# A graph-attention layer: edge codes turned by VectorE in place of TensorE

### What is the reference?

```python
h   = maximum(layernorm(x), 0)
Wh  = h @ W.T
s1, s2 = Wh @ a[:128], Wh @ a[128:]
e   = leaky_relu(s1[:, None] + s2[None, :], 0.2)
e   = where(adj == 0, -1e9, e)
out = x + softmax(e, axis=1) @ Wh
```

### What does the change do?

Rows and columns are dealt out anew. A tile has 128 rows as 4 interleaved sets (k) of 32 rows; a step takes one set, and its partitions are 4 column quarters (q) of 32 rows (b) with 2048 columns each. `s2` is spread by quarter, and `s1` is gathered in the same order. Per step, the edge's 1.0 byte (ScalarE in even steps, VectorE in odd ones) and the ReLU of `s1 + s2` as a byte (ScalarE) are joined bitwise by VectorE on 32-bit words, 4 columns in a word. VectorE turns these words in blocks of 32 x 32. Per tile, two bitwise operations make the masks, read by TensorE as one-byte weights with a stride of 4. In the first group VectorE does half of the low-half subtractions that GpSimd did. The places of the stores, evictions and factors in the engines' loops change as shown. `finish` on GpSimd keeps its operations.

```diff
-    adj_v = adj.rearrange("(g p t) n -> g p t n", t=GT, p=P)
+    adj_v = adj.rearrange("(g i b k) (q j) -> g i k q b j", i=GT, b=B, k=K, q=Q)
...
+    neg8 = [m[:].bitcast(F8).rearrange("p c (m k) -> p c m k", k=K) for m in negm]
+    pos8 = [m[:].bitcast(F8).rearrange("p c (m k) -> p c m k", k=K) for m in posm]
...
 GpSimd
-                for j in range(2 * NX):
...
-                    nc.gpsimd.tensor_tensor(w16[:, t, m, 1, :], w32[j % 2], w16[:, t, m, 0, :],
+                for k in range(NX):
...
+                    nc.gpsimd.tensor_tensor(w16[:, t, 0, 1, :], w32[0], w16[:, t, 0, 0, :],
 ScalarE
+            def edge_ones(r, g, s):
+                n = step_no(r, g, s)
+                act.wait_ge(adj_in[s % NR], 16 * loads_before(r, g, s))
+                wait(act, step_turned, n - NR + 1)
+                settle(act)
+                nc.scalar.activation(edge[s % NR][:].bitcast(F8), adj_sb[s % NR][:].bitcast(U32), ACT.Sign,
+                                     saturate=False).then_inc(ones_act, 1)
+            def sides(r, g, s):
+                n = step_no(r, g, s)
+                act.wait_ge(s1_moved, (r * NG + g) * GT + s // K + 1)
+                wait(act, edge_done, n - NR + 1)
+                settle(act)
+                nc.scalar.activation(side[s % NR][:].bitcast(F8), s2row[:], ACT.Relu, bias=s1_now[:, s:s + 1],
+                                     saturate=False).then_inc(side_ready, 1)
+            def step(r, g, s):
+                if s % 2 == 0:
+                    edge_ones(r, g, s)
+                sides(r, g, s)
...
-                nc.scalar.activation(sign[s % NB].rearrange("q (b k i) -> q b k i", k=2, i=P),
-                                     turned8[s % NE].rearrange("q (b i k) -> q b k i", k=2, i=P), ACT.Sign)\
-                    .then_inc(step_out, 1)
...
                 with act.Fori(1, NG) as g:
                     for s in range(NS):
+                        if s % K == 0:
+                            sums_out_at = s // K
                         step(r, g, s)
                         if s == 0:
                             load_old(r, g - 1)
-                        if s == LAG - 1:
-                            sums_out(r, g - 1)
-                        if s == 5:
-                            store(r, g - 1)
+                        if s % K == K - 1:
+                            sums_out(r, g - 1, sums_out_at)
+                    store(r, g - 1)
 VectorE
-                    last = nc.vector.scalar_tensor_tensor(
-                        out=edge[s % NE][:, i * ACOLS:(i + 1) * ACOLS], in0=s2row[:, s * ACOLS:(s + 1) * ACOLS],
-                        scalar=s1_now[:, i:i + 1], in1=adj_sb[s % NADJ][:, i, :].bitcast(U32),
-                        op0=ALU.add, op1=ALU.mult, saturate=False)
...
+            def edge_ones(r, g, s):
...
+                nc.vector.tensor_scalar(edge[s % NR][:].bitcast(F8), adj_sb[s % NR][:].bitcast(U32), 1.0, None,
+                                        ALU.min, saturate=False).then_inc(ones_dve, 1)
+            def signed(r, g, s):
...
+                dve.wait_ge(side_ready, n + 1)
+                nc.vector.scalar_tensor_tensor(out=edge[s % NR][:], in0=side[s % NR][:], scalar=FLIP,
+                                               in1=edge[s % NR][:], op0=ALU.bitwise_xor, op1=ALU.bitwise_and)\
+                    .then_inc(edge_done, 1)
+            def turn(r, g, s):
...
+                if k == 0:
+                    wait(dve, tile_summed, (r * NG + g) * GT + i - GT + 1)
+                dve.wait_ge(edge_done, n + 1)
+                nc.vector.transpose(negm[i][:, :, k * B:(k + 1) * B], edge[s % NR][:]).then_inc(step_turned, 1)
+            def masks(r, g, i):
...
+                nc.vector.tensor_scalar(posm[i][:], negm[i][:], POS_BIT, 1, ALU.bitwise_and, ALU.logical_shift_left)
+                nc.vector.tensor_scalar(negm[i][:], negm[i][:], NEG_BIT, 3, ALU.bitwise_and, ALU.logical_shift_left)\
+                    .then_inc(masks_ready, 1)
...
             def group(r, g, more):
                 for s in range(NS):
-                    masks(r, g, s)
...
+                    i, k = s // K, s % K
+                    signed(r, g, s)
+                    if s:
+                        turn(r, g, s - 1)
+                    if s % 2 and s + 2 < NS:
+                        edge_ones(r, g, s + 2)
+                    if s % 2 and s + 2 >= NS and more:
+                        edge_ones(r, g + 1, s + 2 - NS)
+                    if k == 0 and i == 1:
+                        masks(r, g, 0)
+                    if k == 1 and i == 1 and more:
+                        move_s1(r, g + 1, 0)
+                    if k == 2:
+                        sums_out(r, g - 1, i)
+                    if s == NS - 1:
+                        turn(r, g, s)
+                        factors(r, g - 1)
+                        masks(r, g, 1)
+                        if more:
+                            move_s1(r, g + 1, 1)
 TensorE
-                last.then_inc(step_turned, 1)
...
+            def tile(r, g, i):
+                v = (r * NG + g) * GT + i
+                pe.wait_ge(pos_part, v - GT + 1)
+                pe.wait_ge(both_ready, v - GT + 1)
+                pe.wait_ge(masks_ready, v + 1)
+                settle(pe)
+                for t in range(NT):
+                    last = product(i, t)
+                last.then_inc(tile_summed, 1)
```

More of the change, by code:

```diff
@@ L56 @@
 XT = 8
-NADJ = 4
-ACOLS = 1024
 GT = 2
[L60 to L64, removed]
+Q = 4
+B = 32
+K = 4
+NR = 4
+BIG = 2.0 ** 60
+GRID = 1536.0 * BIG
+FLIP = 0x08080808
+POS_BIT = 0x20202020
+NEG_BIT = 0x08080808
 def build_gat(nc, x, adj, W, a, out):
@@ L103, in build_gat, with scratch @@
         x_sb = first_stage[:, 0:NT * F].rearrange("p (t f) -> p t f", f=F)
[L104 to L121, removed]
+        taken = [NT * F]
+        def scratch(width):
+            taken[0] += width
+            return first_stage[:, taken[0] - width:taken[0]]
+        w_sb, wsq, ident, quad, fold = (scratch(P) for _ in range(5))
+        wx = scratch(F + 2)
+        eye = scratch(B)
+        qsel = scratch(Q)
+        window = scratch(7 * B)
+        mu, total, total_sq, var, sd, rstd, ns2, on_grid, off_grid = (scratch(NT) for _ in range(9))
+        y = [scratch(2 * XT) for _ in range(3)]
+        s2_spread = [scratch(CW) for _ in range(2)]
+        s1_spread = scratch(Q * NT).rearrange("p (q t) -> p q t", q=Q)
+        off_s1 = scratch(Q * NT)
+        taken[0] = NT * 2 * F1 - 2 * XT * F
+        wh_sum = [scratch(XT * F).rearrange("p (t f) -> p t f", f=F) for _ in range(2)]
+        shared = sb("shared", [P, 2 * XT * F1], F32)
         def floats(start, *shape):
@@ L128, in floats @@
             return v if len(shape) == 1 else v.rearrange("p (t f) -> p t f", f=shape[1])
[L130 to L149, removed]
+        w32 = [floats(i * XT * F1, XT, F1) for i in range(2)]
+        part, both = (floats(i * 2 * GT * F1, GT, 2 * F1) for i in range(2))
+        num = floats(4 * GT * F1, GT, F1)
+        res = floats(5 * GT * F1, GT, F)
+        base = floats(6 * GT * F1, GT, F)
         old = sb("old", [P, GT, F], F32)
-        ident16 = sb("ident16", [P, P], BF16)
         a_sb = sb("a_sb", [P, 2], F32)
+        ones = sb("ones", [P, P], F32)[:]
         mean = sb("mean", [P, F], F32)
@@ L197, in build_gat @@
         x_in = [sem(f"x_in{i}") for i in range(NX)]
-        adj_in = [sem(f"adj_in{i}") for i in range(NADJ)]
+        adj_in = [sem(f"adj_in{i}") for i in range(NR)]
         w_in = sem("w_in")
@@ L274, in rounds, with step_no, loads_before, load_adj @@
                     one(r)
[L276 to L281, removed]
+        def step_no(r, g, s):
+            return (r * NG + g) * NS + s
+        def loads_before(r, g, s):
+            return (r * NG + g) * (NS // NR) + s // NR + 1
         @block.sync
         def _(sp):
[L285 to L289, removed]
+            def load_adj(r, g, s):
+                n = (r * NG + g) * (NS // 2) + s // 2
+                wait(sp, ones_dve if s % 2 else ones_act, n - NR // 2 + 1)
+                sp.dma_start(adj_sb[s % NR][:], adj_v[g, s // K, s % K]).then_inc(adj_in[s % NR], 16)
             sp.dma_start(w_sb, W).then_inc(w_in, 16)
[L292 to L295, removed]
+            for c in range(NC):
+                sp.dma_start(x_sb[:, c * K:(c + 1) * K, :].rearrange("p k f -> p (k f)"), x_v[c])\
+                  .then_inc(x_in[c * K // XT], 16)
             def one_round(r):
-                for k in range(NADJ if isinstance(r, int) else 0, CG):
-                    load_adj(r, 0, k)
+                for s in range(NS):
+                    load_adj(r, 0, s)
                 with sp.Fori(1, NG) as g:
-                    for k in range(CG):
-                        load_adj(r, g, k)
+                    for s in range(NS):
+                        load_adj(r, g, s)
             rounds(sp, one_round)
@@ L404, in relu_out, with sums_out, load_old, store @@
```

(164 more changed lines are left out.)

294 lines of the change are left out of this document (127 added, 167 removed).

### What does the profiler show before the change?

The page is one execution under the profiler, slowest core; times in us unless marked ns, Lnnn a source line. Parts: engine busy times, 40 slices in busy tenths (PEclk is TensorE's granted clock), DMA queues, the critical chain, the costliest instruction groups (busy, mean ns, idle before and its releaser), DMA issues.

```text
span 1202.6 us, 27862 instructions
## 1 busy us (share of the span) xinstructions
PE 1091.6 (91%) x10517; PEld 958.5 (80%) x10517; DVE 1135.7 (94%) x1703; ACT 593.1 (49%) x752; POOL 264.3 (22%) x204
## 2 busy tenths in 40 slices
PE   3554669999999999999999999999999999999997
PEld 2543458888888888888888888888888888888886
DVE  3975999999999999999999999999999999999994
ACT  3555455445455445545445544544554454554452
POOL 2535641111111111111111111111111111111112
PEclk8797789999999999999999999999999999999999
DMA  8120358888888888888888888888888888888870
GB/s 281 36 79 28 117 167 263 261 260 262 254 264 262 264 278 260 256 274 261 257 259 256 268 258 257 277 263 262 268 262 260 263 258 255 264 261 266 277 226 16
DMA packets 83269, 281.38 MB, mean 234 GB/s; under 512 B 5296, under 2 KB 17712, under 8 KB 83248
## 3 DMA queue, kind: packets, MB, share of 16 engines
q1 hardware_dynamic: 74000, 272.71, 72.1%
q10 hardware_dynamic: 9216, 8.39, 2.0%
q0 software_dynamic: 32, 0.00, 0.0%
HBM read 276.89 MB, written 4.19 MB: 234 GB/s over the span
## 4 chain that ended last, share of the span: by engine, by line
issue 79%; POOL 10%; DVE 7%; PE 2%; POOLq 1%; DMA 1%; ACT 0%; SPq 0%; DVEq 0%; ACTq 0%
POOL shared L350 4%; POOL shared L361 3%; DVE shared L555 2%; POOL shared L353 2%; DVE shared L635 1%; DVE shared L644 1%; DVE w L533 1%; PE acc L746 1%; DVE wh L526 1%; DMA w<-in_x_dram 1%; PE turned L755 1%; DVE w L502 0%; POOL w L331 0%; PE acc L786 0%; POOL w L323 0%
## 5 line engine op out<-in xcount | busy, mean ns | idle before, releaser
L805 PE MATMUL acc<-w,shared 128*128 128x258 f16 x8192 | 966.6, 275 | 34.4 <-DVE shared L653 20.0
L805 PEld LDWEIGHTS acc<-w,shared 128*128 128x128 f16 x8192 | 791.7, 98 | 155.1 <-ACT shared L444 21.3
L555 DVE SCALAR_TENSOR_TENSOR shared<-s2row,s_now,adj_sb 128x1024 fp8e5<-128x1024 f32 x512 | 681.9, 1370 | 0.1
L431 ACT ACTIVATE act_carrier<-ident 128x1 f32<-128x1 bf16 x256 | 51.4, 201 | 469.8 <-PE turned L766 465.9
L433 ACT ACTIVATE shared<-turned 128x2048 bf16<-128x2048 fp8e5 x128 | 238.2, 1861 | 0.0
L433 ACT ACTIVATE sign<-turned 128x2048 bf16<-128x2048 fp8e5 x128 | 237.9, 1859 | 0.0
L350 POOL TENSOR_TENSOR shared<-shared 128x258 f32<-128x258 f32 x32 | 51.1, 1596 | 638.4 <-DVE shared L653 638.4
L766 PE MATMUL turned<-ident,shared 128*128 128x128 bf16 x2048 | 155.5, 219 | 12.3 <-DVE shared L555 10.7
L766 PEld LDWEIGHTS turned<-ident,shared 128*128 128x128 bf16 x2048 | 134.6, 97 | 21.7 <-DVE shared L555 12.4
L646 DVE TENSOR_SCALAR shared<-sign 128x2048 f16<-128x2048 bf16 x124 | 101.1, 815 | 0.0
L644 DVE TENSOR_SCALAR shared<-sign 128x2048 f16<-128x2048 bf16 x128 | 92.8, 725 | 2.7 <-PE acc L805 2.7
(11 more groups left out here) (93 smaller groups left out, 322.4 us busy)
## 6 DMA issues: line engine op xcount, KB each, us to landing
adj_sb<-in_adj_dram SPq DMA_DIRECT2D x256, 1024.0 KB, 5.7
w<-in_x_dram SPq DMA_DIRECT2D x8, 512.0 KB, 8.5
old<-in_x_dram ACTq DMA_DIRECT2D x32, 128.0 KB, 3.2
out_dram<-shared ACTq DMA_DIRECT2D x32, 128.0 KB, 1.7
w<-in_L_gnn_W_dram SPq DMA_DIRECT2D x1, 64.0 KB, 1.9
a_sb<-in_L_gnn_a_dram POOLq DMA_DIRECT2D x1, 1.0 KB, 6.5
```

What stands on the lines that cost most here:

```text
L431: nc.scalar.activation(act_carrier[:, s:s + 1], ident16[:, 0:1], ACT.Copy)
L555: last = nc.vector.scalar_tensor_tensor(out=edge[s % NE][:, i * ACOLS:(i + 1) * ACOLS], in0=s2row[:, s * ACOLS:(s + 1) * ACOLS], scalar=s1 ...
L805: last = nc.tensor.matmul(acc[:, 2 * i + m, 0:2 * F1], mask[b][:, o:o + P], w16[:, s * ST + t, m, :, :], start=(s == 0 and t == 0), stop=( ...
```

### How fast was the old version?

| what | value |
|---|---|
| time, median of 3 | 1205.82 us |
| span of the profiled execution | 1202.6 us |
| TensorE (PE) busy | 1091.6 us, 91% |
| weight loads (PEld) busy | 958.5 us, 80% |
| VectorE (DVE) busy | 1135.7 us, 94% |
| ScalarE (ACT) busy | 593.1 us, 49% |
| GpSimd (POOL) busy | 264.3 us, 22% |
| `adj` queue, share of 16 engines | 72.1% (272.71 MB) |

### What happened to the run time?

Run time went up by 126.3%.

The changed kernel takes 2728.77 us, the median of 4 runs (2724.71 to 2731.40), against 1204.95 us: 2.263 times as long, with a 95% interval of 2.260 to 2.267. The profiled execution's span is 2722.9 us.

What follows compares the result with a forecast made beforehand. ScalarE's wait for each group's store was taken to bound the kernel at 34.4 us a group against 32.9, above TensorE's 29.9. 31 groups at 1.5 us more add 46 to 1206, about 1250 us, range 1175 to 1310.

Steps and rivals of the forecast that it cites:

- ScalarE's loop with the store: End of ScalarE's group loop: about 24.5 us of work plus 9 to 11 us waiting for the store, 33.5 to 35.5 us.
- The other side: Store's chain overlaps ScalarE's work more, TensorE paces at about 30 us a group, time near 1115 us; faster given 0.20.
- VectorE and the weights: Per group, VectorE's operations sum to 20 to 29 us; TensorE's products take 29.9 if one-byte weights load like 16-bit ones.
- The first stage and the drain: Outside the steady groups: less edge work and 64 fewer float transposes, against first-group subtractions and a longer drain; taken as even.

### Why was the prediction wrong?

The forecast was 1250 us, slower by 46 us, with a range up to 1310; measured were 2729 us. The direction was right, and the cause that it gave was not the one that made the time.

**The main cause, which the sum left out.** The prediction added up the work of TensorE, VectorE, ScalarE and GpSimd, had no term for the loads of `adj`, and gave no reason for leaving it out. That was the step that failed. It took for granted that a step's 1 MB would go on landing in time; the size, the queue and the number of buffers had indeed stayed the same. But the new row and column order gives the load's source an outermost dimension of 4. Such a load moves 106 GB/s with the DMA engines a quarter busy, where the old one moved 263. A group of 8.65 MB then takes 81.6 us in place of 32.9, and over 31 groups that is 1510 of the 1524 us that the kernel lost. Two runs show it from both sides. With the same bytes at the same addresses issued as four loads with an outermost dimension of 32, the changed kernel took 1508 us at 204 GB/s. With the kernel before left as it is but for loads with an outermost dimension of 4, it took 2662 us at 107 GB/s. The packets in the traces say what is scarce: with the outermost dimension of 4 there are four in progress for 93% of the steady stretch in the changed kernel and for 89% in the kernel before; with the four loads it is sixteen or more for 85%. What the traces don't show is which engines carry them.

The Trainium skill's page "DMA: Bandwidth & Descriptors" (section "Why a DMA increments its semaphore by 16 and not by 1") says that a transfer uses the largest number of engines up to 16 that divides the slowest dimension, other than 1, of both of its access patterns. By that rule this load gets 4 engines. The changed kernel and the kernel before with such loads agree, with DMA shares of 0.25 and 0.26.

**ScalarE's loop with the store: right, but hidden.** ScalarE's queue issues a group's store at the end of its loop, and so waits there for VectorE's and GpSimd's last work on the group. The prediction gave 33.5 to 35.5 us a group: 24.5 of work, and 9 to 11 of standing still behind the last eviction. To see this loop, `adj` was loaded in four loads and only half of it, with all columns still computed, so that transfers didn't bind. A group then took 33.9 us, 10.7 of it idle, and the kernel 1257 us. So the step was right, though not each of its terms. GpSimd's four operations had been put in with their old 0.61, 1.04, 1.06 and 1.50 us; they took 0.61, 1.58, 1.59 and 0.64. That their sum held, 4.2 against 4.4, is luck.

**The other side: right in size.** The prediction's strongest way to a faster kernel was an overlap of the store's chain with ScalarE's work, for 1115 us. With half of `adj` loaded and the store put half a group later as well, the kernel took 1098 us with TensorE full at 112 ns a product (117 were put in, or 29.9 us a group against 28.6). With all of `adj` in four loads the same move only took the kernel from 1508 to 1453 us: the DMA engines were 0.98 busy at 217 GB/s, and at that rate a group's 8.65 MB take 39.9 us.

**VectorE and the weights: right.** The 512-word operations took 0.69 and 0.70 us against 0.67 put in, and VectorE's sum is about 21 us a group, in the range of 20 to 29. The strided one-byte weights load in 98 ns, where the 16-bit ones took 97.

**The first stage and the drain: a small miss.** They were taken as even. Time less 31 groups was 1205 - 31 x 32.9 = 185 us before, and 1257 - 31 x 33.9 = 206 us with half of `adj` in four loads, so about 20 us more there. That this kernel's 1257 us comes so near to the forecast of 1250 is in part two misses that cancel: 20 us too few here, and 31 x 0.5, about 16, too many in the groups, put in at 34.4 us.

### What carries over to other kernels?

When a change deals rows and columns out anew, write down the dimensions of every transfer before any engine's work, and look at the outermost one: a load of the same size on the same queue moved 263 GB/s with 128 partitions outermost, at VectorE's pace, and 106 with 4. In the profile, a DMA share that stayed flat at a quarter, with the engines waiting for the same tile, spoke of how the transfer was cut and not of bandwidth. And an in-order queue that waits for its own group's result closes a loop, which costs the whole chain in every pass; here, with half of `adj` loaded, moving the store by half a group took a loop of 33.9 us to 28.6.

### What did the runs show of the hardware that was not expected?

Cutting each load in four of 32 partitions doesn't give the old rate back: 229 GB/s with the engines full in the kernel before, where one load over 128 partitions moved 263 with the engines 0.84 busy; 204 to 217 in the changed kernel. So full engines have no fixed rate: a packet of 8 KB took 0.31 us in the median with four in progress, and 0.60 with the changed kernel's load cut in four and sixteen in progress; one of 4 KB took 0.16 us in the kernel before, and 0.30 with its load cut in four.
GpSimd is slowed by VectorE's 32-bit masks, which now run beside it, and they by it: adding the old rows took 1.57 us after the change and 1.04 before. In the run with four loads and the later store the same addition took 0.73 us where a late load pushed it behind the masks, and 1.58 beside them in the next group. The second mask took 1.74 us beside GpSimd and 1.22 otherwise. GpSimd's last addition, on the other hand, fell from 1.50 us to 0.64, so its four operations together hardly changed.

```profile
744.66 0.73 POOL L320 TENSOR_TENSOR shared<-shared,old 128x256 f32<-128x256 f32 x1 [7.16 <-DMA old<-in_x_dram]
...
777.79 1.58 POOL L320 TENSOR_TENSOR shared<-shared,old 128x256 f32<-128x256 f32 x1 [0.16 <-DVE rs L679]
```

Issuing a transfer can hold the engine that issues it. With `adj` in four loads and the later store, where the DMA engines were 0.98 busy, ScalarE spent 7.5 to 13.0 us a group on issuing two loads of 64 KB; with half of `adj` loaded and a share of 0.47 it spent 1.36 us. In the changed kernel itself it was 8.7 to 10.1 us. Why it takes so long is not shown.

Waiting also costs clock. In the changed kernel the granted clock was 0.70 of full speed in the steady stretch, against 1.00 before. TensorE's timeline after an idle time of 25 us shows products that start 0.21 us apart at first and 0.11 us apart some 3 us later, the ratio of the two levels of 1.2 and 2.4 GHz:

```profile
911.63 0.37 PE L829 MATMUL acc<-w,posm 128*128 128x258 f16 x1 [25.45 <-DVE negm L551]
...
912.02 0.42 PE L829 MATMUL acc<-w,posm 128*128 128x258 f16 x1
...
912.23 0.42 PE L831 MATMUL acc<-w,negm 128*128 128x258 f16 x1
...
915.09 0.27 PE L831 MATMUL acc<-w,negm 128*128 128x258 f16 x1
...
915.20 0.27 PE L829 MATMUL acc<-w,posm 128*128 128x258 f16 x1
```
